# First layer: scan tile and expert by turns on VectorE, down between gate and up on TensorE

### Which function is being tuned?

```python
def layer0_state_space(x):                       # T = 4096 tokens, D = 256, N = 16 states
    Bm, Cm = x @ W_B.T + b_B, x @ W_C.T + b_C
    Delta = softplus(x @ W_Delta.T + b_Delta + bias_Delta)
    A_bar = exp(A * Delta[..., None])            # T x 256 x 16
    B_bar = 1.0 / A * (A_bar - 1.0) * Bm[..., None, :]
    state = state * A_bar + x[..., None] * B_bar # a scan over the tokens
    return einsum('bdn,bn->bd', state, Cm)

def layer0_experts(x):                           # 32 experts and a shared one, top 8, 256 -> 128 -> 256
    w = top_8_normalised(sigmoid(x @ Wr + br))
    h = silu(x @ Wg[e] + bg[e]) * (x @ Wu[e] + bu[e])
    return shared + sum_e w[:, e] * (h @ Wd[e] + bd[e])

x = layernorm(x + layer0_state_space(x))
x = layernorm(x + layer0_experts(x))
...                                              # second layer: selective scan, 16 experts; not touched
```

### Which lines change?

On VectorE a step's order becomes: gated input of the expert, scaled input of the tile, scan of the tile before, gate times up, driving term, weighing; the scan of a tile thus runs one step later, and with it the copy of the last states. On TensorE a step's order becomes gate, replicate (this step's tile and not the next one's), down, up. On GpSimd the three low parts come ahead of the product of states and C.

```diff
--- before.py
+++ after.py
@@ -454,17 +454,14 @@
                     g = expert_at(i, n)
                     if valid(g):
                         gate(i, n, g, s)
-                    if n + 1 < NT:
-                        if below(i, NCH):
-                            replicate(i, n + 1)
-                    elif n == NT and below(i, NCH - 1):
-                        replicate(i + 1, 0)
-                    if valid(g):
-                        up(n, g, s)
+                    if n < NT and below(i, NCH):
+                        replicate(i, n)
                     if valid(g - LAG):
                         if n - LAG == OFF:
                             start_sums(i, i - 1)
                         down((n - LAG - OFF) % E1, g - LAG)
+                    if valid(g):
+                        up(n, g, s)
                     if n % NQ == 2 and n < NT:
                         for t in range(n - 6, n - 2):
                             if t >= 0 and below(i, NCH):
@@ -508,7 +505,6 @@
                     pe.wait_ge(work_left, j)
                 project(0, j)
             pe.wait_ge(const_ready, CONSTS)
-            replicate(0, 0)
             over_chunks(pe, NCH, lambda c, s, first, last: iteration(c, s))
             iteration(NCH, 0)
             iteration(NCH + 1, 1)
@@ -719,6 +715,12 @@
             def iteration(i, s):
                 for n in range(STEPS):
                     g = expert_at(i, n)
+                    if valid(g - 1):
+                        split_inner((n - 1 - OFF) % E1, g - 1)
+                    if valid(g + 2):
+                        split_gu(n + 2, g + 2)
+                    if valid(g):
+                        split_dn(n, g)
                     if n >= 1 and below(i, NCH):
                         weigh_state(i, s, n - 1)
                     if n == 2 and below(i, NCH):
@@ -727,12 +729,6 @@
                     if n == Q_SPREAD[0] + 2 and has(i, "proj0"):
                         pool.wait_ge(hc_ready, i * NT + n + HR)
                         low_a(i + 1, 0)
-                    if valid(g - 1):
-                        split_inner((n - 1 - OFF) % E1, g - 1)
-                    if valid(g + 2):
-                        split_gu(n + 2, g + 2)
-                    if valid(g):
-                        split_dn(n, g)
                     if n == Q_LOGITS + 1 and has(i, "logits"):
                         pool.wait_ge(xb_high, i)
                         nc.gpsimd.tensor_tensor(xb[1][:, 1 - s], xT[:, :, cols(i - 1)],
@@ -775,7 +771,7 @@
                 dve.wait_ge(drive_ready, c * NT + n + 1)
                 dve.wait_ge(hc_ready, c * NT + n + 1)
                 if n % NQ == 0:
-                    dve.wait_ge(carry_ready, c * (NT // NQ) + n // NQ + 1)
+                    dve.wait_ge(carry_ready, (c + 1) * (NT // NQ) + n // NQ)
                 nc.vector.tensor_tensor_scan(out=h[:, n % HR, :], data0=decay[:, n % AB, :],
                                              data1=rep_ps[n % REP][:], initial=carry[:, n:n + 1],
                                              op0=ALU.mult, op1=ALU.add).then_inc(h_ready, 1)
@@ -851,16 +847,21 @@
                 for n in range(STEPS):
                     g = expert_at(i, n)
                     tile = n < NT and below(i, NCH)
+                    scanned = 1 <= n <= NT and below(i, NCH)
+                    if valid(g):
+                        gated_input(g)
                     if tile:
                         scaled_input(i, s, n)
+                    if scanned:
+                        scan(i, n - 1)
+                    if valid(g):
+                        gate_times_up(i, n, g)
+                    if tile:
                         driving(i, n)
-                        scan(i, n)
                     if valid(g):
-                        gated_input(g)
-                        gate_times_up(i, n, g)
                         weigh(i, n, g)
-                    if tile and n % NQ == NQ - 1:
-                        keep_last_states(i, n - NQ + 1)
+                    if scanned and n % NQ == 0:
+                        keep_last_states(i, n - NQ)
                     if n == Q_RES1 and has(i, "mean_a"):
                         residual_a(i - 1, 1)
                     if n == Q_CENTRE_A and has(i, "mean_a"):
```

### What did one profiled run look like?

One profiled execution on the slowest core, in us unless ns is written; L12 is line 12 of the kernel. 1 busy time (PEld: TensorE's weight loads), 2 busy tenths in 40 slices (PEclk: granted clock), 3 DMA queues, 4 the chain that ended last, 5 costly groups with the idle time before them and its releaser, 6 DMA issues. The chain is left out here.

```text
span 3378.1 us, 39566 instructions
## 1 busy us (share of the span) xinstructions
PE 3018.5 (89%) x11504; PEld 1715.4 (51%) x11504; DVE 2659.2 (79%) x3528; ACT 2297.3 (68%) x3491; POOL 2346.7 (69%) x1680
## 2 busy tenths in 40 slices
PE   3589999999999999998789998999977799999997
PEld 1157676767676667776334433443432344444443
DVE  5989999999999997554799999999997445555543
ACT  2467676767767766664676677667653688888887
POOL 3579888888888887774587888887784244444443
PEclk7689999999999999999899999999999899999999
DMA  3034444444444444553222222222222122222222
GB/s 97 13 89 134 126 132 128 122 134 125 125 131 124 132 120 131 145 147 107 60 69 69 72 72 67 75 69 69 73 72 66 64 99 99 105 105 104 105 105 90
DMA packets 199619, 335.40 MB, mean 99 GB/s; under 512 B 21379, under 2 KB 57380, under 8 KB 199020
## 3 DMA queue, kind: packets, MB, share of 16 engines
q1 hardware_dynamic: 199404, 332.86, 33.1%
HBM read 325.69 MB, written 7.09 MB: 99 GB/s over the span
## 5 line engine op out<-in xcount | busy, mean ns | idle before, releaser
L1452 POOL TENSOR_TENSOR c_hc<-c_h,c_c_rep 128x1024 f32<-128x1024 f32 x256 | 603.2, 2361 | 196.7 <-DVE c_h L1503 139.7
L1503 DVE TENSOR_TENSOR_SCAN c_h<-c_decay,c_carry,c_v_ps 128x512 f32<-128x512 f32 x512 | 632.7, 1276 | 0.0
L1987 POOL TENSOR_TENSOR d_acc<-d_acc,d_prod 128x512 f32<-128x512 f32 x240 | 310.6, 1308 | 449.1 <-DVE d_prod L2055 449.0
L1945 ACT ACTIVATE d_hmid<-d_up,d_b 128x1024 f32<-128x1024 f32 x512 | 531.6, 1117 | 76.6 <-PE d_up L1840 76.4
L1351 ACT ACTIVATE c_decay<-c_dt,c_a_cols 128x512 f32<-128x512 f32 x512 | 359.5, 719 | 299.5 <-DVE c_h L1503 286.8
L1197 PE MATMUL c_y_ps<-c_hc,ident 128*128 128x512 f32 x1024 | 501.5, 613 | 64.5 <-POOL c_hc L1452 55.9
L716 POOL TENSOR_TENSOR ab_inner_low<-ab_inner,ab_inner_high 128x512 fp32r<-128x512 f32 x264 | 341.3, 1293 | 212.2 <-ACT ab_inner_high L583 210.3
L572 ACT ACTIVATE ab_gate_ps<-ab_gate_ps,ab_raw_d 128x512 f32<-128x512 f32 x264 | 174.5, 661 | 416.4 <-PE ab_gate_ps L417 416.4
L698 POOL TENSOR_TENSOR ab_hc<-ab_h,ab_c_rep 128x512 f32<-128x512 f32 x256 | 331.2, 1294 | 72.5 <-DVE ab_h L779 67.2
L2055 DVE SCALAR_TENSOR_TENSOR d_prod<-d_ring,d_b,d_w_rep 128x512 f32<-128x512 f32 x240 | 180.1, 751 | 245.7 <-PE d_ring L1850 190.9
L1840 PE MATMUL d_up<-d_heads,d_w 128*128 128x512 f32 x1024 | 327.6, 437 | 19.7 <-ACT d_hmid L1945 19.7
(11 more groups left out here) (252 smaller groups left out, 6540.5 us busy)
## 6 DMA issues: line engine op xcount, KB each, us to landing
ab_raw_gu<-in_b_experts SPq DMA_DIRECT2D x264, 256.0 KB, 3.5
ab_w_rep<-ab_w_scratch SPq DMA_DIRECT2D x264, 256.0 KB, 3.7
c_c_rep<-c_c_scratch SPq DMA_DIRECT2D x256, 256.0 KB, 3.2
d_w_rep<-d_w_scratch SPq DMA_DIRECT2D x256, 256.0 KB
ab_raw_d<-in_b_experts SPq DMA_DIRECT2D x264, 129.0 KB, 2.1
ab_raw_x<-in_xT SPq DMA_DIRECT2D x32, 256.0 KB, 4.7
out<-xT SPq DMA_DIRECT2D x8, 512.0 KB, 6.1
xT<-in_xT SPq DMA_DIRECT2D x1, 3072.0 KB, 12.2
```

The source lines that it names most:

```text
L1452: nc.gpsimd.tensor_tensor(hc[:, q % HC], h[:, q % HR], c_rep[:, q % BC].unsqueeze(1).broadcast_to([P, PAIR, CH]), ALU.mult).then_inc(hc_re ...
L1503: nc.vector.tensor_tensor_scan(out=h[:, q % HR, m, :], data0=decay[:, i % DEC, :], data1=v_ps[m][:], initial=carry[:, i:i + 1], op0=ALU.mu ...
L1945: nc.scalar.activation(hmid[:, (2 * q + r) % HM], up_ps[(2 * q + r + c * 2 * NU) % UP][:], ACT.Gelu, bias=b1[:, e:e + 1]).then_inc(gelu_re ...
L1987: nc.gpsimd.tensor_tensor(acc[:, s, g, :], acc[:, s, g, :], prod[:, q % PR, :], ALU.add).then_inc(add_ready, 1)
```

### What were the times without the change?

| What | Value |
|---|---|
| Time, median of 3 | 3382.64 us |
| Profiled execution, span | 3378.1 us |
| TensorE matmuls, busy | 3018.5 us (89%) |
| VectorE, busy | 2659.2 us (79%) |
| GpSimd, busy | 2346.7 us (69%) |
| ScalarE, busy | 2297.3 us (68%) |
| VectorE scan of the first layer (line 779), 256 | 327.7 us, 1280 ns each |
| GpSimd low part of gate and up weights (line 704), 264 | 341.3 us, 1293 ns each |

### Did it help?

The edit cost 1.2% of the run time.

The changed kernel takes 3420.91 us (median of four runs, 3420.74 to 3421.79) against 3382.45 us before, a ratio of 1.0116 with a 95% interval of 1.0104 to 1.0128: 38.5 us slower. The prediction was 3350 us, faster, with a range that ended at 3378 us; the time lies outside it and on the other side. The profiled execution took 3419.9 us (span) against 3378.1.

The account below looks back on a forecast made before the run. With VectorE down to about 4.45 us, TensorE sets the pace at 5.0 to 5.1 us a step; with waits 5.2 instead of 5.36 us, 0.15 x 208 = 31 us less, giving 3350 us, range 3318 to 3378.

Parts of the forecast that it names:

- each average, projection and block of state sums: First layer, experts with scan tiles: side jobs falling into the weighing-to-gated-input loop, whose waits give part of the gain back; unsized.
- VectorE's step gets shorter: VectorE, steps with expert and tile: all hand-overs become independent, 0.4 to 0.5 us less a step, about 4.45 us.
- this gives 0.15 us or more a step net: First layer, 208 steps with experts and tiles: a step falls from 5.36 to 5.2 us, 31 us in all.
- the loop that the prediction described: Weighed product, up, next gate, bias and tanh, next gated input in one loop; its waits give part back, unsized.
- the tiles before the first expert come out even: The 56 steps before the first expert: replicating matmul only one operation ahead of its reader cancels the spacing's gain.
- GpSimd's new order has slack: GpSimd, order of its operations in a step: the new order has slack; no size given.
- The strongest way to the other side, 3403 us: VectorE's spacing gains little, tighter loop leaves side jobs less room: 0.1 us more a step; slower by over 0.2%: chance 0.12.

### Why was the prediction wrong?

**The main cause is one wait a chunk that the prediction did not price.** Once a chunk, two steps into a new round of experts, TensorE seeds the two banks of down's sums with the bias, and it may do so only when VectorE has added the old sums to the residual, at the end of VectorE's step. Moving down ahead of up moved the seeding with it. TensorE then idled about 2.3 us (1.4 us in the last chunk) and ran 3.4 or 6.8 us at 1.2 GHz, and the step took 10.67 us instead of 5.98 in the mean; seven times the difference is 33 us of the 38.5 us lost. With up put ahead of the seeding at that one step and nothing else changed, the kernel took 3397.3 us instead of 3420.9; with only VectorE's residual made earlier it took 3398.7 us. Either one takes away 22 to 24 us. With up ahead of the seeding 1.2 us of each such step stayed, for up then waits for VectorE (1.08 us in the trace). With the residual earlier the seeding still waited 0.41 us: the step took 6.21 us in the three chunks without a drop of the clock and 7.8 us or more in the four with 3.4 us at 1.2 GHz. By that difference of 1.6 us the clock makes about half of the 33 us, an estimate. The prediction listed "each average, projection and block of state sums" as side jobs in TensorE's loop, but not this job, and none with a wait of its own.

**That VectorE's step gets shorter was right, though its price was misread.** The forecast was 0.4 to 0.5 us less, from four dependent hand-overs (an operation that reads what the one before it wrote) that become independent. It set 0.79 us from start to start against 0.61 us and called the operation ahead the same 0.69 us; but the one ahead of the 0.79 us took 0.76 us. By those two rows a dependent operation starts 0.03 us after its predecessor's end and an independent one 0.08 us before it, 0.11 us apart, and four times that is 0.45 us. The trace of the changed kernel has 4.34 us for a plain step against 4.87 us, 0.53 us less. Over all steps VectorE's busy share fell from 91.6% to 82.6% of longer steps, from about 5.0 to 4.6 us a step.

**That this gives 0.15 us or more a step net was wrong.** The prediction took the means over all steps (VectorE busy 4.9 us, TensorE at most 5.2 us of 5.36 us) and made a gain of 31 us of the difference. But steps aren't alike. Only some were set by VectorE, and those gained in full: 4.87 to 4.34 us for three plain ones. Two in which ScalarE loads two activation tables stayed as they were (6.16 and 7.02 us before and after), for ScalarE works there without a pause, as in this one (timeline of the changed kernel):

```profile
860.84 1.28 ACT L583 ACT_TABLE_LOAD   x1
862.13 0.66 ACT L583 ACTIVATE ab_work_ps<-ab_work_ps,eps 128x512 f32<-128x512 f32 x1
862.81 1.28 ACT L587 ACT_TABLE_LOAD   x1
864.11 0.58 ACT L587 ACTIVATE ab_work_ps<-ab_work_ps 128x512 f32<-128x512 f32 x1
864.60 0.71 ACT L547 ACTIVATE ab_decay<-ab_step,ab_a_cols 128x512 f32<-128x512 f32 x1
865.21 0.65 ACT L568 ACTIVATE ab_gate_ps<-ab_gate_ps,ab_raw_d 128x512 f32<-128x512 f32 x1
```

Others gave their gain back at once: step 29 fell from 5.92 to 5.19 us, and step 30, which has an average on TensorE and in which its matmuls follow without a pause, rose from 6.06 to 6.74 us. The largest single loss is step 0, 1.4 of the 3.5 us that the longer steps take back in a chunk. There up waits for the weighed product, behind a step in which ScalarE has loaded tables, while VectorE still has to scale the normalised chunk (timeline of the changed kernel):

```profile
989.07 0.69 DVE L790 SCALAR_TENSOR_TENSOR ab_tanh<-ab_tanh,ab_gate_ps 128x512 f32<-128x512 f32 x1 [2.57 <-ACT ab_tanh L573]
...
992.76 0.68 DVE L807 TENSOR_TENSOR ab_inner<-ab_up_ps,ab_w_rep 128x512 f32<-128x512 f32 x1
...
993.50 0.50 PE L429 MATMUL ab_up_ps<-ab_xb_high,ab_gu_high 128*128 128x512 f32 x1 [0.59 <-DVE ab_inner L807]
...
995.62 0.47 PE L417 MATMUL ab_gate_ps<-ab_xb_high,ab_gu_high 128*128 128x512 f32 x1 [0.45 <-DVE ab_tanh L790]
```

VectorE is late by ScalarE's 2.57 us, up waits 0.59 us for its weighing, gate 0.45 us for its gated input, and the step that follows takes 5.71 us instead of 4.33. So the loop that the prediction described (weighing, up, gate, tanh, gated input) is there. Outside the step with the seeding, longer and shorter steps cancel to 0.1 us a chunk. That is read from the two traces; no run takes out the loop alone, and how much of the other 2.1 us of losses is the loop's isn't shown.

**That the tiles before the first expert come out even was wrong**, by 6.6 us. The prediction had the two terms, the shorter spacing and the replicating matmul that now comes only one operation ahead of its reader, but the second is the larger: at 1.2 GHz that matmul takes 0.80 us, VectorE waits 0.30 us for it, and a tile takes about 2.83 us instead of 2.70. With VectorE's old order and the matmul one tile ahead put back for these 56 steps, on top of up ahead of the seeding, the kernel came to 3387.9 us, 0.23% above the time before and 0.22% less than without it. TensorE's granted clock there rose with it, from 0.68 to 0.75, so the shares of order and clock aren't told apart.

**That GpSimd's new order has slack was right**: in 1,100 us of the changed kernel TensorE's down waited 2.1 us for GpSimd's low part. Too little was made of it: with GpSimd's old order, the later scan and up ahead of the seeding the kernel took 3623.9 us.

**The strongest way to the other side, 3403 us, named the tight loop and little gain of spacing.** The direction came true, for another reason: the spacing gained in plain steps what was forecast, all steps but the one with the seeding came out even over a chunk, and what was lost is that step's wait, with the tiles before the first expert.

The three orders belong together. TensorE's new order alone, in the kernel before, took 3425.6 us (up comes too late for VectorE, 74.7 us of waits); VectorE's and GpSimd's with up still ahead of down took 3483.5 us (TensorE's up waits some 150 us for the weighing, over 1,100 us).

### What carries over to other kernels?

When an engine's order is turned round, list every rare job that travels with the moved piece and what each one waits for; here a job of four matmuls, done once in 33 steps, cost more than 3.4 us of gain a chunk could pay. Read a gain step by step, by what set each of them, and not from the mean busy time, for a shorter step of one engine helps only where that engine ended the step. And where a new order closes a loop through two engines, look for the steps that it makes longer, as step 0 here.

### What did the runs show of the hardware that was not expected?

A wait of TensorE of 2.3 us, with four float32 matmuls of 33 rows behind it, was followed by a granted clock of 0.50 for 3.4 or 6.8 us, from the seeding itself on or just behind it, in each of six chunks; so was one of 1.4 us in the last (6.8 us). With a wait of 0.41 us there was such a stretch of 3.4 us in four of seven chunks, and with up in place of the wait in none. At the lower clock the four matmuls took 3.55 us and not 1.98, and down's matmuls started 0.43 us apart (951.74 and 952.17) instead of 0.23. The Trainium skill, "TensorE: Matmul & The Clock Gate", section "Wait — 56ns, not 53.3ns?", gives 426.7 and 215.7 ns from start to start for 512 columns at 1.2 and 2.4 GHz; this trace agrees with the first, and its 0.23 us is a little above the second.

On VectorE all four dependent hand-overs of a step became shorter once another operation stood between: from start to start by 0.12 to 0.18 us (0.79 to 0.61 us behind the gated input, 0.78 to 0.66 us behind the scaled input), and the plain step by 0.53 us. The Trainium skill, "VectorE: DVE Perf Modes", section "The DRAIN you can't avoid", reports a chain of eight copies as equally long with a semaphore after each or only after the last; no run here repeats that chain; where an operation reads what the one just before it wrote and waits for it, this trace has the longer spacing.
